# Storing LSTM states by the position's remainder by four, and cutting the three-position windows into four slots instead of three

### Which function is being tuned?

```python
h = relu(einsum('ts,bsh->bth', adj, x @ Wg0 + bg0))        # x: (64, 128, 128), T = 128 positions
h = relu(einsum('ts,bsh->bth', adj, h @ Wg1 + bg1))
for p in range(1, 5):                                      # windows of p positions
    nw = 128 // p
    wins = h[:, :nw * p, :].reshape(64 * nw, p, 128)
    last = lstm_last(Wih[p-1], Whh[p-1], bih[p-1], bhh[p-1], wins)   # p steps, last hidden state
    h = h.at[:, arange(nw) * p + (p - 1), :].set(last)     # overwrites each window's last position
x = layernorm(x + h)
# then a second graph layer: aggregate with a normalised adjacency, two products with batch norms,
x = layernorm(x + second_layer(x))
# LSTM step: g = x_t @ Wih.T + h @ Whh.T + bias; c = sig(f)*c + sig(i)*tanh(g); h = sig(o)*tanh(c)
```

### What does the change do?

The state is stored by the position's remainder by four: position t lies in row t % 4 * 32 + t // 4. The windows of two and four then read runs of 16 rows (512 dense columns). The 42 windows of three are cut by their index's remainder by four into four slots of 11, 11, 10 and 10 rows a half, every third row, 352 or 320 columns. So each stream has 28 steps where it had 25. The order comes from a column-permuted copy of the adjacency, which the second aggregation of the graph layer uses and which is one more load. `x_res` stays in natural order, so the residual sums read `hT` and `x_res` by different patterns.

```diff
@@ -29,11 +29,29 @@
 V_BIH, V_BHH, V_B1, V_G1, V_BE1, V_B2, V_G2, V_BE2, V_END = 0, 16, 32, 34, 36, 38, 39, 40, 41
 
-WIN = {2: 16, 3: 14, 4: 16}
-SLOTS = (
-    ((2, 0, 0), (2, 0, 2), (2, 1, 0), (2, 1, 2), (3, 0, 0), (3, 0, 2), (3, 1, 1), (4, 0, 0), (4, 1, 0)),
-    ((2, 0, 1), (2, 0, 3), (2, 1, 1), (2, 1, 3), (3, 0, 1), (3, 1, 0), (3, 1, 2), (4, 0, 1), (4, 1, 1)),
-)
+ROWS = T // 4
+
+
+SLOTS = tuple(tuple([(2, half, s + 2 * c) for half in range(2) for c in range(2)]
+                    + [(3, half, s + 2 * c) for half in range(2) for c in range(2)]
+                    + [(4, half, s) for half in range(2)]) for s in range(2))
+
+
+def count(p, i):
+
+    return len(range(i, T // 3, 4)) if p == 3 else 16
+
+
+def first_row(p, i, j):
+
+    if p == 2:
+        return (2 * (i % 2) + j) * ROWS + i // 2 * 16
+    if p == 4:
+        return j * ROWS + i * 16
+    t = 3 * i + j
+    return t % 4 * ROWS + t // 4
+
+
 
 STEPS = tuple(tuple((p, half, i, j) for p, half, i in slots for j in range(p)) for slots in SLOTS)
 NSTEP = len(STEPS[0])
...
@@ -72,10 +90,10 @@
 
 def sources(p, half, i):
 
-    first, last = i * WIN[p] * p, (i + 1) * WIN[p] * p - 1
-    size = WIN[p - 1] * (p - 1)
-    n = (T // (p - 1)) // WIN[p - 1]
-    return [slot_done(p - 1, half, k) for k in range(first // size, min(last // size, n - 1) + 1)]
+    if p == 3:
+        ends = sorted({(3 * i + j) % 4 // 2 for j in range(3) if (3 * i + j) % 2})
+        return [slot_done(2, half, e + 2 * c) for e in ends for c in range(2)]
+    return [slot_done(3, half, k) for k in range(4)]
 
...
@@ -155,6 +173,7 @@
         gf = at("gf", 160, [P, 2, NT])
         gg = at("gg", 164, [P, 2, NT])
         go = at("go", 168, [P, 2, NT])
+        adj_rows = at("adj_rows", 160, [P, P])
         cell = at("cell", 172, [P, 2, NT])
         anorm = at("anorm", 172, [P, P])
         lw_raw = at("lw_raw", 176, [P, 7, 512])
...
@@ -268,15 +287,20 @@
 
         def windows(buf, p, half, i, j):
 
-            n = WIN[p] * p
-            return buf[:, half, i * n:(i + 1) * n, :].rearrange("p (w j) b -> p w j b", j=p)[:, :, j, :]
-
-        def wb(ap, p):
-            return ap[:, 0:WIN[p] * HB].rearrange("p (w b) -> p w b", b=HB)
-
-        def early(buf, half, i):
-
-            return buf[:, half, i * 32:(i + 1) * 32, :].rearrange("p (w j) b -> p w j b", j=4)[:, :, 0:3, :]
+            row, step = first_row(p, i, j), 3 if p == 3 else 1
+            return buf[:, half, row:row + step * (count(p, i) - 1) + 1:step, :]
+
+        def wb(ap, n):
+            return ap[:, 0:n * HB].rearrange("p (w b) -> p w b", b=HB)
+
+        def last_positions(buf, half, i):
+
+            return buf[:, half, i * 64:(i + 1) * 64, :].rearrange("p (w j) b -> p w j b", j=4)[:, :, 3, :]
+
+        def early(half, i):
+
+            return (x_res[:, half, i * 32:(i + 1) * 32, :].rearrange("p (w j) b -> p j w b", j=4)[:, 0:3, :, :],
+                    hT[:, half, :, :].rearrange("p (j w) b -> p j w b", j=4)[:, 0:3, i * 8:(i + 1) * 8, :])
 
         def one_buf(n):
 
...
@@ -341,7 +365,8 @@
 
             for q in range(1, Q):
                 load(0, q)
-            sp.dma_start(mats[:, NFIRST * P:], mats_d[:, NFIRST * P:]).then_inc(mats_in, 16)
+            sp.dma_start(mats[:, NFIRST * P:], mats_d[:, NFIRST * P:-P]).then_inc(mats_in, 16)
+            sp.dma_start(adj_rows[:, :], mats_d[:, -P:]).then_inc(rows_in, 16)
             sp.dma_start(vecs[:, :], vecs_d).then_inc(vecs_in, 16)
             sp.dma_start(lw_raw[:, 0, :], lw_d[:, 0, :]).then_inc(lw_in[0], 16)
             sp.dma_start(lw_raw[:, 1:, :], lw_d[:, 1:, :]).then_inc(lw_in[1], 16)
...
@@ -462,9 +487,10 @@
                 for q in range(Q):
                     pe.wait_ge(h1_ready, r * Q + q + 1)
                     data_stationary(q, h1T, wg1, hw_done)
+                pe.wait_ge(rows_in, 16)
                 for q in range(Q):
                     pe.wait_ge(hw_ready, r * Q + q + 1)
-                    data_stationary(q, ynat, adjT, ag2_done)
+                    data_stationary(q, ynat, adj_rows[:, :], ag2_done)
                     if q == Q - 2:
                         if r == 0:
                             pe.wait_ge(ahat_ready, 1)
...
@@ -504,7 +530,7 @@
                         pe.wait_ge(w.gate_read, min(gates_before(s, k - 1) + c + 1, gates_before(s, k)))
                     if 3 - c < len(laid):
                         pe.wait_ge(raw_out, laid[3 - c] + 1)
-                    last = split_products(wb(bank[4 * s + c], p), ihw(p), gate, hi, lo, True, j == 0)
+                    last = split_products(wb(bank[4 * s + c], count(p, i)), ihw(p), gate, hi, lo, True, j == 0)
                     if j == 0:
                         last.then_inc(w.gate_done, 1)
                 for c, n in enumerate(EARLY.get((s, k), ())):
...
@@ -1043,7 +1070,7 @@
                 dve.wait_ge(w.h_full, k + 1)
                 if p == 4 and j == 3:
                     dve.wait_ge(xres_in[half], 16)
-                    x_at = windows(x_res, p, half, i, j)
+                    x_at = last_positions(x_res, half, i)
                     V.tensor_tensor(x_at, x_at, full, ALU.add).then_inc(w.h_ready, 1)
                     return
                 V.tensor_copy(hi, full).then_inc(w.h_hi, 1)
...
@@ -1052,10 +1079,10 @@
 
             def add_early(half, i):
                 dve.wait_ge(xres_in[half], 16)
-                for of, n in (slot_done(3, half, c) for c in range(3)):
+                for of, n in (slot_done(3, half, c) for c in range(4)):
                     dve.wait_ge(win[of].h_full, n)
-                V.tensor_tensor(early(x_res, half, i), early(x_res, half, i), early(hT, half, i),
-                                ALU.add).then_inc(early_sum, 1)
+                x_at, h_at = early(half, i)
+                V.tensor_tensor(x_at, x_at, h_at, ALU.add).then_inc(early_sum, 1)
 
             def ln_stats(st, n, src):
 
...
@@ -1333,7 +1360,7 @@
         "xs": np.ascontiguousarray(a(x).reshape(2, HB, T, P).transpose(3, 0, 2, 1)),
         "mats": np.ascontiguousarray(np.concatenate(
             [a(L0_gnn_Wg0), row(L0_gnn_bg0), adj.T, adj, a(L0_gnn_Wg1), row(L0_gnn_bg1),
-             a(L1_gnn_W1).T, w2], axis=1)),
+             a(L1_gnn_W1).T, w2, adj.T[:, np.arange(T).reshape(ROWS, 4).T.reshape(T)]], axis=1)),
         "lw": np.ascontiguousarray(np.concatenate([wT(L0_gnn_Wih), wT(L0_gnn_Whh)[:, 1:]], axis=1)),
         "vecs": np.ascontiguousarray(np.concatenate(
             [by_gate(L0_gnn_bih), by_gate(L0_gnn_bhh), chan(L1_gnn_b1), chan(L1_gnn_g1), chan(L1_gnn_be1),
```

More of the change, by code:

```diff
@@ L198, in build @@
         first_in, graph_in, mats_in, vecs_in = sem("first_in"), sem("graph_in"), sem("mats_in"), sem("vecs_in")
-        x_first = sem("x_first")
+        x_first, rows_in = sem("x_first"), sem("rows_in")
         lw_in = [sem("lw_in0"), sem("lw_in1")]
@@ L518, in window_step @@
                     for c, gate in enumerate(ALL_GATES):
-                        split_products(wb(bank[4 * s + c], p), hhw(p), gate, wb(hs_hi[:, s, :], p),
-                                       wb(hs_lo[:, s, :], p), False, True,
+                        split_products(wb(bank[4 * s + c], count(p, i)), hhw(p), gate,
+                                       wb(hs_hi[:, s, :], count(p, i)), wb(hs_lo[:, s, :], count(p, i)), False, True,
                                        None if c else (w.h_ready, k)).then_inc(w.gate_done, 1)
@@ L712, in window_gates @@
                 w = win[s]
-                p, _, _, j = STEPS[s][k]
-                n = WIN[p] * HB
+                p, _, i, j = STEPS[s][k]
+                n = count(p, i) * HB
                 if k == 0:
@@ L724, in window_tanh @@
                 w = win[s]
-                n = WIN[STEPS[s][k][0]] * HB
+                p, _, i, _ = STEPS[s][k]
+                n = count(p, i) * HB
                 act.wait_ge(w.cell_ready, k + 1)
@@ L1010, in step_cell @@
                 w = win[s]
-                p, _, _, j = STEPS[s][k]
-                n, before = WIN[p] * HB, gates_before(s, k)
+                p, _, i, j = STEPS[s][k]
+                n, before = count(p, i) * HB, gates_before(s, k)
                 c, i, f, g = (x[:, s, 0:n] for x in (cell, gi, gf, gg))
@@ L1028, in h_places @@
                     return tuple(windows(x, p, half, i, j) for x in (hT, h_hi, h_lo))
-                return tuple(wb(x[:, s, :], p) for x in (hbuf, hs_hi, hs_lo))
+                return tuple(wb(x[:, s, :], count(p, i)) for x in (hbuf, hs_hi, hs_lo))
             def step_full(s, k):
                 w = win[s]
-                p, _, _, _ = STEPS[s][k]
+                p, _, i, _ = STEPS[s][k]
                 dve.wait_ge(w.gate_read, gates_before(s, k + 1))
                 dve.wait_ge(w.tanh_ready, k + 1)
-                V.tensor_tensor(h_places(s, k)[0], wb(go[:, s, :], p), wb(gg[:, s, :], p),
+                V.tensor_tensor(h_places(s, k)[0], wb(go[:, s, :], count(p, i)), wb(gg[:, s, :], count(p, i)),
```

### What did one profiled run look like?

How to read it: one execution, slowest core, us unless ns; L and a number is a source line. 1 busy time by engine, 2 the same in 40 slices (tenths; PEclk the granted TensorE clock), 3 DMA queues, 4 the chain that set the end, 5 groups by cost and what they waited for, 6 DMA issues and landing times.

```text
span 423.9 us, 5791 instructions
## 1 busy us (share of the span) xinstructions
PE 408.3 (96%) x2082; PEld 328.7 (78%) x2082; DVE 328.8 (78%) x728; ACT 296.0 (70%) x540; POOL 34.5 (8%) x45
## 2 busy tenths in 40 slices
PE   9999999999999999999999999999999999899982
PEld 8998899987777888999998788778767665344782
DVE  5587767687867877777787788888789797597995
ACT  2466666668767866766677556575989988794686
POOL 2740000000000000000000000000000000580400
PEclk9999999999999999999999999999999999999997
DMA  8330200000900000000000000000000000000046
GB/s 290 147 101 1 73 28 2 2 0 0 369 28 2 1 0 2 0 2 0 1 2 0 2 0 0 0 2 0 2 0 2 1 0 2 0 1 0 2 162 236
DMA packets 5932, 15.46 MB, mean 36 GB/s; under 512 B 784, under 2 KB 1296, under 8 KB 5520
## 3 DMA queue, kind: packets, MB, share of 16 engines
q1 hardware_dynamic: 5616, 14.83, 9.5%
q10 hardware_dynamic: 288, 0.26, 0.2%
HBM read 10.90 MB, written 4.19 MB: 36 GB/s over the span
## 4 chain that ended last, share of the span: by engine, by line
PE 62%; DVE 22%; ACT 13%; issue 2%; DVEq 0%; ACTq 0%
PE bank L414 12%; PE bank L418 12%; PE bank L415 12%; PE bank L424 9%; PE bank L616 7%; PE bank L559 6%; PE bank L540 3%; ACT x L865 2%; DVE cell L1023 2%; ACT gg L727 2%; DVE lnst L1251 2%; DVE hbuf L1036 2%; DVE gi L1021 2%; DVE x_res L1057 2%; ACT x L753 1%
## 5 line engine op out<-in xcount | busy, mean ns | idle before, releaser
L727 ACT ACTIVATE gg<-cell 128x512 f32<-128x512 f32 (+1 forms) x50 | 30.6, 613 | 57.4 <-DVE cell L1023 41.2
L414 PE MATMUL bank<-h_hi,lw_lo 128*128 128x512 f32 (+1 forms) x182 | 70.6, 388 | 0.0
L418 PE MATMUL bank<-h_lo,lw_hi 128*128 128x512 f32 (+1 forms) x182 | 70.6, 388 | 0.0
L415 PE MATMUL bank<-h_hi,lw_hi 128*128 128x512 f32 (+1 forms) x182 | 70.5, 388 | 0.0
L414 PE MATMUL bank<-hs_hi,lw_lo 128*128 128x512 f32 (+1 forms) x128 | 49.6, 387 | 0.2 <-DVE hs_hi L1049 0.2
L670 ACT ACTIVATE gi<-bank,lbias 128x512 f32<-128x512 f32 (+1 forms) x66 | 44.1, 668 | 8.2 <-PE bank L418 6.3
L418 PE MATMUL bank<-hs_lo,lw_hi 128*128 128x512 f32 (+1 forms) x128 | 49.1, 384 | 0.0
L415 PE MATMUL bank<-hs_hi,lw_hi 128*128 128x512 f32 (+1 forms) x128 | 48.8, 382 | 0.0
L670 ACT ACTIVATE go<-bank,lbias 128x512 f32<-128x512 f32 (+1 forms) x66 | 44.6, 675 | 0.0
L670 ACT ACTIVATE gg<-bank,lbias 128x512 f32<-128x512 f32 (+1 forms) x66 | 44.3, 671 | 0.0
L418 PEld LDWEIGHTS bank<-h_lo,lw_hi 128*128 128x128 f32 x182 | 34.2, 188 | 6.8
(11 more groups left out here) (132 smaller groups left out, 795.2 us busy)
## 6 DMA issues: line engine op xcount, KB each, us to landing
x_res<-xs_dram SPq DMA_DIRECT2D x2, 2048.0 KB, 11.0
out_dram<-x SPq DMA_DIRECT2D x16, 256.0 KB, 2.0
xt_in<-xT_dram SPq DMA_DIRECT2D x15, 256.0 KB, 3.7
lw_raw<-lw_dram SPq DMA_DIRECT2D x1, 1536.0 KB, 9.0
mats<-mats_dram SPq DMA_DIRECT2D x1, 384.0 KB, 5.2
lw_raw<-lw_dram SPq DMA_DIRECT2D x1, 256.0 KB, 4.9
xt_in<-xT_dram ACTq DMA_DIRECT2D x1, 192.0 KB, 3.5
mats<-mats_dram SPq DMA_DIRECT2D x1, 192.0 KB, 3.1
```

The costliest lines, as they stand in the source:

```text
L414: nc.tensor.matmul(out, lw_lo[:, wk, cols], hi, start=start, stop=False)
L415: nc.tensor.matmul(out, lw_hi[:, wk, cols], hi, start=False, stop=False)
L418: return nc.tensor.matmul(out, lw_hi[:, wk, cols], lo, start=False, stop=stop)
L727: nc.scalar.activation(gg[:, s, 0:n], cell[:, s, 0:n], ACT.Tanh).then_inc(w.tanh_ready, 1)
```

### How fast was the old version?

| what | value |
|---|---|
| median of 3 runs | 424.73 us (424.7 to 425.25) |
| profiled execution | 425.76 us, span 423.9 us |
| PE busy | 408.3 us (96%), 2082 matmuls |
| DVE busy | 328.8 us (78%) |
| ACT busy | 296.0 us (70%) |
| PE, 190 to 200 us (slots of three) | busy 10.00, DVE 8.07, ACT 6.95 |
| PE, 250 to 260 us (slots of four) | busy 10.00, DVE 8.82, ACT 5.44 |
| chain that ended last | PE 62%, DVE 22%, ACT 13%, issue 2% |
| DVE product `hbuf<-go,gg`, 128x512 | mean 691 ns |

### Faster or slower?

Change in run time: +0.35%.

The changed kernel takes 426.56 us (median of 7 runs, lowest 426.23), the kernel before 424.84 us beside it: ratio 1.0035, 95% interval 1.0022 to 1.0047. It is slower by about 1.5 us, and outside the range of the prediction. One of the seven runs took 831.35 us and is not in the ratio. The profiled execution took 426.6 us, span 424.8 us.

A forecast was written before the change was run, and what follows sets the result against it. TensorE was taken to set the pace in the windowed LSTM, busy nine tenths or more from 110 to 270 us. Terms: -2.8 + 1.8 + 0.4 = -0.6 us, giving 424.1 us, range 422.5 to 425.8.

The forecast's parts named there:

- 0.4 us of stalls: Windowed LSTM: the chain from recurrent product to next `hs_hi` shrinks less than the TensorE work hiding it, adding 0.4 us.
- the first and the last term: In the windowed LSTM: 2.8 us saved on strided input products, and 0.4 us added by stalls.
- the stride costs 9.5 ns a product: Input products of windows of two and four: strided columns cost about 9.5 ns more each than dense ones.
- of 3.3 us, 2.8 us reach the end: 348 dense input products save 3.3 us at most; 2.8 us counted, as the last slots of four overlap the layer norm.
- +1.8 us for 114 more products: Windows of three: eight slots instead of six, 57 products each, over the same columns, add 1.8 us.
- the whole 16 ns beyond the columns: TensorE products of three: of 0.2025 us at 448 columns, 16 ns don't shrink with the width.
- The 1.1 us of slack: Beside a slot's first step: `hs_hi` ended at 228.96, its product started at 230.06; an estimated 0.2 us stays.
- The prediction's way to the other side: Slack gone, sixteen first-step spots stall some 0.15 us each: 2.4 us, giving 426.1 us; slower had chance 0.20.
- 0.2 us to spare: Beside a slot's first step: the estimated slack left of 1.1 us between `hs_hi` and its product after the change.

### Why was the prediction wrong?

Forecast were 424.1 us (422.5 to 425.8) and a small gain, as the sum of three terms: 2.8 us saved by dense columns in the windows of two and four positions, 1.8 us for 114 more products in those of three, 0.4 us of stalls. The changed kernel takes 426.56 us against 424.84, ratio 1.0035. The failed steps are the first and the last term: the saving stayed in waits for VectorE, and the stalls were far larger. By the starts of TensorE's products the part of the windows is cut into stages, named by the positions of their windows, and an end stage with the layer norm beside the last slots of four.

**The main cause.** TensorE's products did become cheaper in sum, by 3.4 us, but their waits grew by 4.3 us, mainly because in the stages of three and four VectorE's loop, with its waits for ScalarE, was as long as TensorE's or longer. Cutting the windows of three into four slots makes that stage 2.29 us longer (69.70 to 71.99 us): about 1.0 us of products and 1.3 us of waits. With the cut undone and the dense columns kept, the stage takes 69.63 us and the kernel is at 0.9990 of the one before; with the cut alone it is at 1.0051. The dense columns can't pay for it, since in the stage of four they bring 0.29 us where the products fell by over a microsecond.

**Right: the stride costs 9.5 ns a product.** Input products of 512 columns went from 0.2380 to 0.2273 us, 10.7 ns. About 1 ns of it shows in the dense recurrent products beside them too.

**Wrong: of 3.3 us, 2.8 us reach the end.** This is the term of the saving, and it was mis-sized by more than half. The stages of two and four together gained 1.21 us (0.92 and 0.29), and the kernel with dense columns and the old slots was only some 0.4 us faster in time. I argued that only the last slots of four are bound by the layer norm and took busy digits of nine for a TensorE pace. The chain of waits of the kernel before shows VectorE and ScalarE and no product of TensorE from 242 to 278 us; a turn there is 5.45 us of VectorE with its wait for tanh, and the 24 products beside it took 5.6 us before and 5.44 now. TensorE shows no gap in most of that stretch of the kernel before, since it pays once, at the end: 1.05 us before the first transpose, 1.48 us now. From the first to the last of the eight residual sums in this stage VectorE takes 33.83 us before and 33.81 now. With these sums left out of its work, that stage took 42.92 us with strided and 41.52 us with dense columns, and the two kernels were 0.03% apart.

**Mis-sized the other way: +1.8 us for 114 more products.** I took the whole 16 ns beyond the columns for a fixed part. At 352 and 320 columns it is 14 and 13 ns, and the 456 products of three positions together take only 0.65 us more than the 342 did. (The stage shows 1.0 us, since its first nine products stand in the stage of two as cut.)

**Wrong: 0.4 us of stalls.** The mechanism was named: beside a slot's first step only 21 products hide VectorE's way to the other stream's next hidden state. The size was not. The 1.1 us of slack was read for `hs_hi` at the one spot where the slot beside it has 512 columns. At the ordinary spots of three it was 0.7 to 0.8 us, and for `hs_lo`, which the products in fact wait for, 0.4 to 0.5; in the changed kernel next to nothing is left. In the stage of three recurrent products wait 1.3 us at six of eight such spots, 0.5 us go at the change from two to three positions, and the waits outside that stage grow too: some 0.6 us beside the steps of one position, 1.0 in the stage of four, 0.7 in the end stage. The prediction's way to the other side, 0.15 us at each of sixteen spots and 426.1 us, came nearest, partly by luck: the stage has eight such spots, and the other waits are not in it. I had treated the spots as single chains with 0.2 us to spare. VectorE's loop of three turns is 8.60 us at 320 columns and TensorE's 8.36, so a shift doesn't stay local. Moving two splits of VectorE behind the hidden state, out of that chain, lengthened its loop by 0.70 us a turn and the kernel by 4.5 us; shortening the low part of a finished slot's state, which took the loop to 8.48 us, took 0.64 us off the stage and brought the kernel to 1.0017.

**Why the loop doesn't shrink with the columns.** The product `hbuf<-go,gg` took 691 ns at 512 columns, 623 at 448, 522 at 352 and 488 at 320: 1.06 ns a column and some 150 ns beside. The Trainium skill's page VectorE: DVE Perf Modes, in the section on the trn2 errata, gives (N + 151) / 0.96 ns for an fp32 `tensor_tensor` add of N columns, and calls it exact at 512 and 2048. As an estimate for this product that is 691, 624, 524 and 491 ns; the trace agrees within 3 ns. TensorE's product has 13 to 17 ns beside its columns at the granted 2.4 GHz, ten times less, so narrower slots move the balance to VectorE.

**What stays open.** The four stages, with a start 0.22 us earlier, give +0.9 us of span between the two profiled executions, the medians +1.7 and the ratio +1.5. The profiled run of the kernel before was above its median by 0.9 us, and the starts of the second graph product vary by 0.8 us between the eight traces. The added load of 64 KB shows no cost: the first stage began at 103.54 and 103.78 us in the two traces without it and at 102.61 to 103.76 in the six with it. In the end stage the products became 0.7 us cheaper and the stage as long as before (35.41 and 35.43 us); what paces it, and the waits beside the steps of one position, no run isolated.

### What carries over to other kernels?

When an engine looks full, read the chain of waits of each stage, not the busy digits: engines that alternate over two streams can hide a second pace only a few per cent behind, as here, and a saving on the first engine ends there. The chain is not enough: in the stage of four it named VectorE before the change, but in the stage of three it stayed on TensorE in both kernels, and only the slack of `hs_lo` (0.4 to 0.5 us) and the length of VectorE's loop told. Before cutting slots narrower, work out the other engines' whole turn with its round trips at the new width, since their fixed part per operation was here ten times TensorE's. The two operations that had stood in a wait cost 0.70 of their 0.83 us a turn when moved out of it, so a reordering has to be judged by the loop and not by the chain.

### What did the runs show of the hardware?

A stride in the moving operand had a price in one case and none in another: runs of 32 columns (128 bytes), two or four positions apart, cost 10.7 ns more than dense ones at 512 columns (0.2380 against 0.2273 us), while three apart they cost next to nothing beside dense recurrent products (0.2031 against 0.2025 us at 448 columns, 0.1605 against 0.1609 at 352, 0.1466 against 0.1465 at 320). Whether the width or the distance makes the difference was not tried.
